# Attention with q and k in two float32r parts, stacked in four 32-row bands, and P times V in 512-column pieces

### What is the reference?

```python
q = q.reshape(B, N, H, 2, HD); k = k.reshape(B, N, H, 2, HD); v = v.reshape(B, N, H, 2 * HD)
def sdpa(qi, ki):
    s = jnp.einsum('bnhd,bmhd->bhnm', qi, ki) * scale
    p = jax.nn.softmax(s, axis=-1)
    return jnp.einsum('bhnm,bmhe->bhne', p, v)
o = sdpa(q[:, :, :, 0], k[:, :, :, 0]) - lam * sdpa(q[:, :, :, 1], k[:, :, :, 1])
...
x = x + attention(xn) + ffn(xn)      # ffn: top 2 of 8 experts, 1024 slots each, gelu
```

### What does the change do?

q and k are split into two float32r parts (one VectorE operation, where three were) and stored as float32 in one DRAM tensor, through three staging slots in place of two. A stack has three terms of 8 rows, 24 rows and the two rows of the negated maximum, and lies in a band of 32 rows; two heads share a ring slot, so that the four bands hold the two maps of two heads. The rows of ones are set by GpSimd instead of 20 DMAs. The maximum pairs alternate between the two heads of a slot, and the last twelve heads of the attention stage leave no slot without a pair. `pv` treats 512 columns at once, at the start of a key tile.

```diff
-NTERM = 6
+NTERM = 3
...
-NPART = 3
-Q_RUNS = ((0, 1, 0), (1, 1, 0), (2, 1, 0), (3, 1, 1), (4, 1, 1), (5, 1, 2))
-K_RUNS = ((0, 3, 0), (3, 2, 0), (5, 1, 0))
-HEAD_DMAS = 2 * (len(Q_RUNS) + len(K_RUNS))
-HALF = 64
+NPART = 2
+TERM_PARTS = ((0, 2), (1, 2), (0, 3))
+HEAD_DMAS = 2 * len(TERM_PARTS)
+BAND = 32
+PAIRS = 5
+PART_SLOTS = 3
...
-            return j != 12 and not (j == 4 and g % 2 == 1)
+            return g >= G - 12 or j != 12 and not (j == 4 and g % 2 == 1)
...
+        def pair_of(m):
+            i, r = divmod(m, 4 * TB)
+            return 2 * i + r % 2, r // 2
...
-                nc.vector.scalar_tensor_tensor(out=rest[:, s, :], in0=banks[:, 2 * s:2 * s + 2, :].rearrange("p a n -> p (a n)"),
-                                               scalar=SCALE if n % 4 < 2 else 1.0, in1=parts[:, s, 0, :],
-                                               op0=ALU.mult, op1=ALU.subtract).then_inc(rest_ready, 1)
-                dve.wait_ge(rest_ready, n + 1)
-                link(nc.vector.tensor_copy(parts[:, s, 1, :], rest[:, s, :]))
-                nc.vector.tensor_tensor(parts[:, s, 2, :], rest[:, s, :], parts[:, s, 1, :], ALU.subtract).then_inc(parts_ready, 1)
+                nc.vector.scalar_tensor_tensor(out=parts[:, n % PART_SLOTS, 1, :], in0=banks[:, 2 * s:2 * s + 2, :].rearrange("p a n -> p (a n)"),
+                                               scalar=SCALE if n % 4 < 2 else 1.0, in1=parts[:, n % PART_SLOTS, 0, :].bitcast(F32),
+                                               op0=ALU.mult, op1=ALU.subtract).then_inc(parts_ready, 1)
...
+            def band(g, s, rows):
+                first = BAND * (2 * (g % 2) + s)
+                return slice(first, first + rows)
...
-                g, j = divmod(m, 2 * TB)
+                g, j = pair_of(m)
...
-                    rows = slice(HALF * s, HALF * s + STACK)
+                    rows = band(g, s, STACK)
...
-                rows = slice(HALF * s, HALF * s + SROWS)
+                rows = band(g, s, SROWS)
...
-                columns = slice(half * CH // 2, (half + 1) * CH // 2)
                 for q in range(4):
-                    mm = pe.matmul(banks[QUAD * q:QUAD * q + VP, OT_BANK, columns], v_ring[:, g % SLOTS, kt, :],
-                                   probs[:, kt % PSLOTS, q, columns], start=(kt == 0 and half == 0), stop=(kt == TB - 1),
+                    mm = pe.matmul(banks[QUAD * q:QUAD * q + VP, OT_BANK, :], v_ring[:, g % SLOTS, kt, :],
+                                   probs[:, kt % PSLOTS, q, :], start=(kt == 0), stop=(kt == TB - 1), skip_group_check=True)
...
-                    pv_before(g, kt, 0)
+                    pv_before(g, kt)
                     if 4 * kt == TURN_AT and g > 0:
                         turn_entry(g)
                     scores_t(g, kt, 0)
                     if first is not None:
                         smax(first, (1, 0))
                     scores_t(g, kt, 1)
-                    pv_before(g, kt, 1)
                     scores_t(g, kt, 2)
                     if second is not None:
                         smax(second, (1, 0))
                     scores_t(g, kt, 3)
```

More of the change, by code:

```diff
@@ L36 @@
 INVERT_AT = 12
-RING = 10
+RING = 2 * 5
 EARLY = 16 * 8
@@ L71, in sem @@
             return ctx.enter_context(nc.semaphore(name))
-        q_stack = nc.dram_tensor("q_stack", (G, 2, NPART, HD, N), BF16, kind="Internal").ap()
-        k_stack = nc.dram_tensor("k_stack", (G, 2, NPART, HD, N), BF16, kind="Internal").ap()
+        qk_stack = nc.dram_tensor("qk_stack", (G, 2, 2 * NPART, HD, N), F32, kind="Internal").ap()
         v_heads = nc.dram_tensor("v_heads", (G, P, TB, VP), F32, kind="Internal").ap()
@@ L96, in build_program @@
         arena_r = at("arena_r", SLAB_R, SLAB_X + SLAB_T + SLAB_V)
-        arena_q = sb("arena_q", [P, 5 * N], F32)
-        qk_ring = sb("qk_ring", [P, SLOTS, 2, N], BF16)
-        later_slots = arena_q[:, :].bitcast(BF16).rearrange("p (k i n) -> p k i n", k=5, i=2)
+        heads_at = -(-nc.sbuf_base // 32) * 32
+        sb("slab_heads", [P, PAIRS * 2 * N], F32)
+        heads_qk = nc.alloc_sbuf_tensor_at("heads_qk", [P, PAIRS * 2 * N], F32R, offset=heads_at)[:, :].rearrange(
+            "p (k i n) -> p k i n", k=PAIRS, i=2)
+        parts = nc.alloc_sbuf_tensor_at("parts", [P, PART_SLOTS * 2 * N], F32R, offset=heads_at + 4 * 2 * N)[:, :].rearrange(
+            "p (s c n) -> p s c n", s=PART_SLOTS, c=NPART)
+        w_qk = nc.alloc_sbuf_tensor_at("w_qk", [P, KC * 2 * D], F32, offset=heads_at + 4 * (PAIRS * 2 * N - KC * 2 * D))[:, :].rearrange(
+            "p (k n) -> p k n", k=KC)
         v_ring = sb("v_ring", [P, SLOTS, TB, VP], F32)
@@ L116, in build_program @@
         att_rows = arena_v[:, 0:G * TB * VW].rearrange("p (t n) -> p t n", t=TB)
[L117 to L122, removed]
         w_v_router = sb("w_v_router", [P, KC, D + E], F32)
@@ L168, in build_program @@
         rows_out = slabs_r[:, 2, :].rearrange("p (s t d) -> p s t d", s=2, t=4)
-        row_half = sb("row_half", [P, 2, 2, 2 * TB], F32)
+        row_half = sb("row_half", [P, 4, 2, 2 * TB], F32)
         row_neg = sb("row_neg", [P, 2, 2 * TB], F32)
-        neg_parts = sb("neg_parts", [P, 2, 2, NEG, TB], BF16)
-        neg_blocks = sb("neg_blocks", [P, 2, QUAD], BF16)
+        neg_parts = sb("neg_parts", [P, 2, 2, NEG, TB], F32R)
+        neg_blocks = sb("neg_blocks", [P, 2, QUAD], F32)
         NEG_DMAS = 2 * P // QUAD
@@ L220, in build_program @@
         part1_ready = sem("part1_ready")
-        rest_ready = sem("rest_ready")
         parts_ready = sem("parts_ready")
-        parts_out = [sem(f"parts_out{i}") for i in range(2)]
+        parts_out = [sem(f"parts_out{i}") for i in range(PART_SLOTS)]
         v_psum = sem("v_psum")
@@ L244, in build_program @@
         v_in = [sem(f"v_in{i}") for i in range(SLOTS)]
-        ones_in = sem("ones_in")
+        ones_set = sem("ones_set")
         neg_in = [sem(f"neg_in{i}") for i in range(RING)]
@@ L308, in slot_after @@
             return pairs_before.index(pairs)
+        def pair_of(m):
+            i, r = divmod(m, 4 * TB)
+            return 2 * i + r % 2, r // 2
         def join_slot(h):
-            return slot_after(2 * TB * (h + 1))
+            return slot_after(4 * TB * (h // 2 + 1))
         def neg_turn_slot(h):
@@ L317, in invert_slot @@
             return 2 * TB * (g + 1) + INVERT_AT
-        late_heads = range(EARLY // (2 * TB) - 1, G)
+        late_heads = range(EARLY // (2 * TB) - 2, G)
         def from_first(eng, s, value):
@@ L338, in score_before @@
             return place if place < TURN_AT else place - 1
+        assert all(neg_turn_slot(h) + 6 <= 2 * TB * (h - h % 2) for h in late_heads)
         block = ctx.enter_context(nc.Block())
@@ L373, in load_head @@
             def load_head(g):
+                k = g // 2 % PAIRS
+                if g < RING and g % 2 == 0:
+                    sp.wait_ge(ones_set, k + 1)
                 for s in range(2):
[L375 to L379, removed]
+                    band = BAND * (2 * (g % 2) + s)
+                    for j, (q, kk) in enumerate(TERM_PARTS):
+                        sp.dma_start(heads_qk[band + j * HD:band + (j + 1) * HD, k, :, :].bitcast(F32),
+                                     qk_stack[g, s, q:kk + 1:kk - q].rearrange("c d n -> d c n")).then_inc(head_in[g % RING], 16)
             def load_v(g):
@@ L388, in neg_rows_in @@
                 for s in range(2):
-                    rows = heads_qk[g % RING][HALF * s + STACK:HALF * s + SROWS, 0, :].rearrange("r (t b i) -> r t b i", b=P // QUAD, i=QUAD)
+                    band = BAND * (2 * (g % 2) + s) + STACK
+                    rows = heads_qk[band:band + NEG, g // 2 % PAIRS, 0, :].bitcast(F32).rearrange("r (t b i) -> r t b i", b=P // QUAD, i=QUAD)
                     for b in range(P // QUAD):
@@ L398, in _ @@
                     n = 4 * b + m
-                    stack = q_stack if m < 2 else k_stack
                     g0 = b * H + (m % 2) * (H // 2)
-                    to = stack[g0:g0 + H // 2].rearrange("g s j d n -> (g s) j d n")
+                    to = qk_stack[g0:g0 + H // 2, :, NPART * (m // 2):NPART * (m // 2 + 1)].rearrange("g s j d n -> (g s) j d n")
                     sp.wait_ge(parts_ready, n + 1)
                     for j in range(NPART):
-                        sp.dma_start(to[:, j, :, :], parts[:, n % 2, j, :]).then_inc(parts_out[n % 2], 16)
+                        sp.dma_start(to[:, j, :, :], parts[:, n % PART_SLOTS, j, :].bitcast(F32)).then_inc(parts_out[n % PART_SLOTS], 16)
             def load_down(e, s):
@@ L415, in _ @@
             load_down(0, 0)
-            for s in range(2):
-                sp.wait_ge(parts_out[s], 16 * NPART * 8)
+            for k in range(PART_SLOTS):
+                sp.wait_ge(parts_out[k], 16 * NPART * len(range(k, 4 * B, PART_SLOTS)))
+            load_head(0)
+            load_head(1)
             sp.wait_ge(scattered, 16 * 2 * NT)
@@ L422, in _ @@
```

(88 more changed lines are left out.)

### Where does the old version spend its time?

The page is one execution under the profiler, slowest core; times in us unless marked ns, Lnnn a source line. Parts: engine busy times, 40 slices in busy tenths (PEclk is TensorE's granted clock), DMA queues, the critical chain, the costliest instruction groups (busy, mean ns, idle before and its releaser), DMA issues.

```text
span 1882.2 us, 39524 instructions
## 1 busy us (share of the span) xinstructions
PE 1731.3 (92%) x15490; PEld 748.3 (40%) x15490; DVE 1484.4 (79%) x1672; ACT 1385.1 (74%) x2622; POOL 513.5 (27%) x1012
## 2 busy tenths in 40 slices
PE   6563699999999999999999999999999999999998
PEld 5321588888888422222222222222222222222226
DVE  5653377777776788998899898989999999999823
ACT  4111354445544699999899998999999999999993
POOL 0474100000000035454454545452121212112140
PEclk9796799999999999999999999999999999999999
DMA  8574433222220311111111111111101111100002
GB/s 286 183 246 142 141 116 99 62 67 91 90 90 24 105 40 41 40 40 41 33 48 33 48 33 46 36 47 23 32 22 32 24 30 28 26 15 5 5 2 90
DMA packets 105737, 122.36 MB, mean 65 GB/s; under 512 B 25768, under 2 KB 79656, under 8 KB 104528
## 3 DMA queue, kind: packets, MB, share of 16 engines
q1 hardware_dynamic: 99408, 103.06, 18.9%
q0 software_dynamic: 6144, 16.79, 2.8%
HBM read 72.77 MB, written 46.40 MB: 63 GB/s over the span
## 4 chain that ended last, share of the span: by engine, by line
PE 76%; ACT 15%; issue 3%; DVE 2%; SPq 1%; another core or an unknown queue 1%; DMA 1%; ACTq 0%; DVEq 0%
PE banks L1075 24%; PE banks L1063 15%; ACT arena_t L712 12%; PE banks L1130 10%; PE banks L1045 10%; PE banks L1110 10%; PE banks L1150 2%; ACT o_raw L691 2%; PE banks L996 2%; PE banks L1214 1%; PE banks L1024 1%; PE banks L1093 1%; SPq L425 1%; ACT arena_q L646 0%
## 5 line engine op out<-in xcount | busy, mean ns | idle before, releaser
L866 DVE TENSOR_REDUCE row_half<-banks 128x2 f32<-128x1024 f32 x1024 | 1190.5, 1218 | 165.2 <-PE banks L1045 164.0
L712 ACT ACTIVATE arena_t<-banks 128x512 f32<-128x512 f32 x2048 | 1084.7, 598 | 64.3 <-PE banks L1063 38.7
L1075 PE MATMUL banks<-arena_t,v_ring 128*17 128x256 f32 x8192 | 645.1, 387 | 35.3 <-ACT o_raw L691 35.2
L1075 PEld LDWEIGHTS banks<-arena_t,v_ring 128*17 128x17 f32 x8192 | 136.2, 95 | 416.5 <-issue 241.7
L1063 PE MATMUL banks<-arena_q 50*128 50x512 bf16 x960 | 286.8, 385 | 1.9 <-ACT arena_t L712 1.9
L1063 PE MATMUL banks<-qk_ring 50*128 50x512 bf16 x896 | 266.7, 387 | 6.7 <-ACT arena_t L712 4.1
L1045 PE MATMUL banks<-arena_q 48*128 48x512 bf16 x960 | 269.6, 383 | 0.0
L1045 PE MATMUL banks<-qk_ring 48*128 48x512 bf16 x896 | 252.6, 386 | 10.2 <-DMA qk_ring<-k_stack 9.1
L676 ACT ACTIVATE arena_t<-banks 128x512 f32<-128x512 f32 x128 | 76.5, 598 | 220.8 <-PE banks L1110 212.1
L584 POOL TENSOR_TENSOR neg_parts<-row_neg,ones_bf 128x16 bf16<-128x16 f32 x64 | 16.7, 260 | 728.0 <-DVE row_neg L873 727.8
L1130 PE MATMUL banks<-w_parts,hidden_parts 128*128 128x256 f32 x1536 | 196.3, 286 | 0.0
(11 more groups left out here) (133 smaller groups left out, 1329.1 us busy)
## 6 DMA issues: line engine op xcount, KB each, us to landing
slot_rows<-arena_r SPq DMA_DIRECT2D x8, 1024.0 KB, 8.8
arena_r<-slot_rows SPq DMA_DIRECT2D x16, 512.0 KB, 5.5
expert_rows<-arena_r SPq DMA_DIRECT2D x16, 512.0 KB, 3.3
q_stack<-arena_q SPq DMA_DIRECT2D x24, 256.0 KB
k_stack<-arena_q SPq DMA_DIRECT2D x24, 256.0 KB
arena_q<-q_stack SPq DMA_DIRECT2D x360, 16.0 KB
qk_ring<-q_stack SPq DMA_DIRECT2D x336, 16.0 KB
v_heads<-arena_v SPq DMA_DIRECT2D x4, 1088.0 KB, 6.8
```

What stands on the lines that cost most here:

```text
L712: nc.scalar.activation(probs[:, kt % PSLOTS, q, :], banks[:, ST_BANKS[ring_place(i) % 3], :], ACT.Exp).then_inc(exp_done, 1)
L866: nc.vector.tensor_reduce(halves[:, :, j // 2], banks[:, SMAX_PAIRS[m % 2]:SMAX_PAIRS[m % 2] + 2, :], AX.X, ALU.max, negate=True).then_inc ...
L1075: mm = pe.matmul(banks[QUAD * q:QUAD * q + VP, OT_BANK, columns], v_ring[:, g % SLOTS, kt, :], probs[:, kt % PSLOTS, q, columns], start=(k ...
```

### How fast was the old version?

| what | value |
|---|---|
| time, median of 3 runs | 1879.24 us (1875.8 to 1882.22) |
| profiled execution: its time, span | 1884.14 us, 1882.2 us |
| busy share of the span: PE, PEld, DVE, ACT, POOL | 92%, 40%, 79%, 74%, 27% |
| the same from 1200 to 1300 us (attention): PE, DVE, ACT | 96%, 91%, 94% |
| the same from 300 to 350 us (experts): PE, DVE, ACT | 100%, 73%, 46% |
| the same from 150 to 200 us (q and k): PE, DVE, ACT, DMA | 31%, 34%, 17%, 56% |
| chain that ended last, by engine: PE, ACT, DVE | 76%, 15%, 2% |

### What did the forecast say?

TensorE was taken to pace attention, with ScalarE and VectorE becoming the limit after the change. From 1879 us, 25 us off in attention and about zero for q and k gave 1854 us, between 1822 and 1886.

### Faster or slower?

New time over old: 1.4692, so slower.

The changed kernel takes 2754.93 us (median of 10 runs, 2738.56 to 2781.05) against 1875.76 us (median of 10 runs of the kernel before): ratio 1.4692, 95% interval 1.4619 to 1.4764. It is slower by 879 us. The ratio leaves out one run of the changed kernel, 2781.05 us, as a slow one.

What follows compares the result with a forecast made beforehand.

Steps and rivals of the forecast that it cites:

- TensorE would need less time for a key tile: Attention stage: joining P times V saves about 51 us of TensorE over 512 key tiles, and four bands free more.
- the four bands free more: Attention stage: a maximum pair of a head of the other parity runs beside the scores, freeing more than the joined piece.
- The float32r operands cost nothing in columns: Matmuls with float32r operands: 189.9 us for 768 matmuls of 512 columns, 0.25 us each, so no added cost.
- Paying the start once saves about 0.1 us per key tile: P times V in attention: one 512-column piece for two of 256 saves an estimated 51 us of TensorE over 512 key tiles.
- this starving of ScalarE: Attention, part of the slower case: the longer P times V piece starves ScalarE; about 1894 us together, slower given 0.13.
- slow store stage: q and k stores, part of the slower case: bound by bytes, loses 15 us; about 1894 us together, slower given 0.13.
- I expect ScalarE and VectorE to become the limit: Attention stage: these two engines, which waited for TensorE, would set the pace after the change; 25 us off.
- a quarter of VectorE's idle: Attention stage: about this share of the 101.4 us VectorE waits before its maxima is won back, 25 us off.
- About zero: q and k stage: 4 MB more stores are given back by one VectorE operation for three and a third slot.

### Why was the prediction wrong?

The prediction was 1854 us, faster by 25. The measured time is 2754.93 us, slower by 879, far outside the range of 1822 to 1886.

**The main cause: TensorE's clock stayed at half (1.2 GHz) through most of the attention stage, because the score and maximum matmuls use 24 and 26 rows in place of 48 and 50.** The kernel before, with only those matmuls cut to 24 and 26 rows, took 2696.0 us in place of 1879.57 and stood at a granted clock of 0.50 for the whole stage. How the rows act is less clear. With 48 and 50 rows the clock fell in the gap ahead of attention (0.55 from 636 to 640 us) and was back at 1.00 from 644 us; two later falls, at 906 and 1135 us, ended within 4 us, some 19 us after the last transposes of a head's output. In the changed kernel all 24 rises of the stage come within 3 us after the start of these transposes, four matmuls of 128 rows once a head; most were lost again after about 7 us. That the transposes raise it is read from these times and was not tried by itself.

**The step that failed is that TensorE would need less time for a key tile.** The prediction let the joined P times V piece save about 0.1 us per key tile, 51 us over 512 of them, and let the four bands free more. It took every duration from the kernel before and charged the shorter rows nothing, without a reason. A key tile took 4.10 us at the low clock in place of 2.19, and the granted clock was 0.55 on average from 640 to 2700 us. "The float32r operands cost nothing in columns" is not what went wrong: the 0.25 us for a matmul was read rightly, and bf16 operands with 24 and 26 rows brought the same low clock. That the clock can fall was to be read in the gap of the kernel before. The Trainium skill, "TensorE: Matmul & The Clock Gate", section "What's actually happening", says that the throttled state is the default and that activity releases it. The kernel before agrees in that gap. The changed kernel differs: the profile counts TensorE as busy for all of 4.00 us in each 4 us from 640 to 652, at 0.50.

**"Paying the start once saves about 0.1 us per key tile" was right for TensorE and wrong for the kernel.** At the full clock the piece keeps TensorE 0.99 us against two times 0.56. But with this piece alone put into the kernel before, the time rose from 1879.57 to 2012.03 us, ratio 1.0721 (1.0653 to 1.079), at a mean clock of 0.973. The exponentials that ScalarE still has to do when the piece starts take less time than the piece and the next score, and ScalarE idled 0.37 us in a key tile, 176.5 us from 660 to 1960 us. The prediction named this starving of ScalarE, but only as the way to a slower kernel, at 1894 us together with a slow store stage; the piece alone costs 132 us.

**"I expect ScalarE and VectorE to become the limit" did not come.** Both waited for TensorE, from 700 to 2690 us ScalarE 773.6 us ahead of its exponentials and VectorE 855.5 us ahead of its maxima. Where the changed kernel with P times V back in halves ran at the full clock, a head took 19.0 us against 18.85 before. VectorE then stood idle 24.7 of 300 us before its maxima, against 23.7 in the kernel before. So the shorter rows and the four bands gained nothing that can be seen there. The prediction had counted on a quarter of VectorE's idle; with float32r, the bands, P times V in halves and the full clock none of it was won.

**"About zero" for the q and k stage held, give or take 4 us.** The first attention score came at 638.2 us, against 634.1.

The two parts do not add up: the piece alone costs 132 us, all the rest of the change with P times V in halves 518 us (2397.36 us), both together 879. At the low clock the piece itself lasts about 1.84 us. And with halves the clock, once back at 1874 us, stayed for 414 us, where with the long piece it was lost after 21 us at most. That TensorE's waits for ScalarE bring these falls fits the traces and is not shown: the kernel with the long piece and 50 rows waits too and stood at 1.00.

With a 128-row matmul added ahead of each maximum pair the changed kernel took 2409.51 us, 345 us less with more work. Its clock was 1.00 from about 787 to 2258 us, but this does not separate rows from waits: the added matmuls ran for 146 us at 0.50, the rise came with the transposes, and the added work also fills TensorE's waits.

What stays open: why 24 of 64 groups of transposes brought the full clock back and the others did not; whether it would come back without them; and whether float32r with long stacks would hold it, which was not tried. The kernel before with 24 and 26 rows, and those with 34 rows (2050.18 us) and 32 (2051.75 us), rest on one run each.

### What carries over to other kernels?

Before a matmul is made to use fewer rows of the array, try the short rows alone in the old kernel and read the granted clock at the stage's start: here that alone cost 816 us. TensorE's busy share does not tell the clock: with 24 and 26 rows it was busy for 100 of 100 us at 0.50, and in the kernel before for 96 of 100 us at 1.00. At the low clock a head took 31.8 us in place of 19.0, which outweighs any saving of a few tenths of a microsecond per key tile. And when two pieces are joined into one on an engine that feeds another through a short ring, compare the length of the joined piece with the work that the ring holds.

### What did the runs show of the hardware?

- With the same instructions in the same order, 24 and 26 rows instead of 48 and 50 took the attention stage from a granted clock of about 1.00 to 0.50 and the time from 1879.57 to 2696.0 us, with TensorE shown busy for 100 of 100 us in four windows of the stage.
- With 34 rows the kernel took 2050.18 us and with 32 rows 2051.75: crossing 32 rows changed nothing, and both clock levels alternated in stretches of up to several hundred us.
- In the changed kernel the clock rose 24 times in the attention stage, each time within 3 us after the start of four transposes of 128 rows. Most of these stretches lasted about 7 us.
- Adding a 128-row matmul ahead of each maximum pair made the changed kernel 345 us faster; the clock was 1.00 from about 787 to 2258 us.
- At the full clock two scores and a maximum pair start together in the changed kernel (within 0.01 us at 1609.44 us). In the kernel before the second score starts 0.23 us after the first and the pair (1198.89 after 1198.66 us). The Trainium skill, "TensorEngine Tiling (Array Packing)", section "Key Properties", says that tiles operate independently; the trace agrees.
